# Sign sums of the second batch's heads taken two heads at a time, in a stack of four graph attention layers

## What was changed

For the second batch (maps 10 to 17) the sign sums of heads 10 and 11 are issued together after k = 5 of map 10, those of 12 and 13 after k = 5 of map 12, and so on; before, each head had its own group after k = 4 (after k = 2 in map 17). The second head of a pair has its signs in `mask_off`, which was needed only up to the `off_sums` of the first batch, and its sums in the other half of the PSUM bank. ScalarE makes the signs of head m + 1 in the iteration of head m; in the iteration of map 10 it makes those of head 10 first and then those of head 11. On VectorE the `head_scale` of map 17 stands right behind that map's last tile instead of in the next map. One small matmul more at the start touches the second half of the bank.

```diff
--- before.py
+++ after.py
@@ -77,8 +77,13 @@
 EARLY_SOURCES = T // 2
 
 
-SIGNS_AT = {FIRST_HEAD: 6, LAST_HEAD: 2}
+SIGNS_AT = {FIRST_HEAD: 6}
 SIGNS_MOSTLY_AT = 4
+
+
+
+PAIRS_FROM = FIRST_HEAD + H
+PAIR_AT = 5
 
 
 
@@ -202,8 +207,19 @@
         aux_a, aux_b = ps[:, 4:6, :], ps[:, 6, :]
         SUMS_BANK = 7
         SUMS = T * SQ
-        sums_ps = ps[:, SUMS_BANK, 0:SUMS]
-        totals_ps = ps[:, SUMS_BANK, SUMS:SUMS + H * 6]
+
+        def sums_ps(m):
+
+            lo = SUMS if m > PAIRS_FROM and (m - PAIRS_FROM) % 2 else 0
+            return ps[:, SUMS_BANK, lo:lo + SUMS]
+
+        def totals_ps(b):
+
+            return ps[:, SUMS_BANK, SUMS:SUMS + H * 6] if b == 0 else ps[:, 6, 0:H * 6]
+
+        def sign_of(m):
+
+            return mask_off if m > PAIRS_FROM and (m - PAIRS_FROM) % 2 else sign
         wa_ps = ps[:, 0, 0:2]
         wa_rest_ps = ps[:, 6, 2 * V2 + D + 2 * H:2 * V2 + D + 2 * H + 4]
         warm_ps = ps[:, 7, 0:P]
@@ -680,12 +696,14 @@
             def head_scale(m):
 
                 i, b, hd = m - FIRST_HEAD, batch_of(m), head_of(m)
-                dve.wait_ge(sign_used, T * (i + 1))
+
+                of = m + 1 if m >= PAIRS_FROM and (m - PAIRS_FROM) % 2 == 0 else m
+                dve.wait_ge(sign_used, T * (of - FIRST_HEAD + 1))
                 if hd == 0:
                     nc.vector.tensor_reduce(totals[:].rearrange("p h c -> p (h c)"),
-                                            totals_ps.rearrange("p (t w) -> p t w", w=3), AX_X, ALU.add)
-
-                nc.vector.transpose(sums_turned[:].rearrange("p t s -> p (t s)"), sums_ps).then_inc(sums_read, 1)
+                                            totals_ps(b).rearrange("p (t w) -> p t w", w=3), AX_X, ALU.add)
+
+                nc.vector.transpose(sums_turned[:].rearrange("p t s -> p (t s)"), sums_ps(m)).then_inc(sums_read, 1)
                 dve.wait_ge(sums_read, i + 1)
                 nc.vector.tensor_reduce(sums[:], sums_turned[:, :, 0:6].rearrange("p t (c w) -> p t c w", w=3), AX_X,
                                         ALU.add).then_inc(sums_added, 1)
@@ -878,6 +896,8 @@
                         head_work(m - 2)
                     if k == (FIRST_SCALE_AT if m == FIRST_HEAD + 1 else SCALE_AT) and m > FIRST_HEAD:
                         head_scale(m - 1)
+                    if m == LAST_HEAD and k == T - 1:
+                        head_scale(m)
             scale_values(LAST_HEAD + 1)
 
             l2_a, l2_b, l3_a, l3_b = range(LAST_HEAD + 1, MAPS)
@@ -886,7 +906,6 @@
                 if k == 0:
                     weigh(LAST_HEAD - 2)
                 if k == 2:
-                    head_scale(LAST_HEAD)
                     head_work(LAST_HEAD - 1)
                 if k == 3:
                     weigh(LAST_HEAD - 1)
@@ -1096,8 +1115,14 @@
                     if hd == 0:
                         act.wait_ge(weights_split, b + 1)
 
-                wait_for(act, sign_used, T * (i - 1) + k + 1)
-                nc.scalar.activation(sign[:, k, :], r_row[:, m % ROWS, :], ACT.Sign,
+                if m <= PAIRS_FROM:
+                    wait_for(act, sign_used, T * (i - 1) + k + 1)
+                else:
+
+                    act.wait_ge(sign_used, T * (i - 2) + k + 1)
+                    if m == PAIRS_FROM + 1:
+                        act.wait_ge(off_done, 4)
+                nc.scalar.activation(sign_of(m)[:, k, :], r_row[:, m % ROWS, :], ACT.Sign,
                                      bias=batch_cols[:, b, MINUS_Q, k, hd:hd + 1]).then_inc(sign_ready, 1)
 
             def tanh(m):
@@ -1152,14 +1177,21 @@
             scale_h(0)
             first_part(0)
             for m in range(FIRST_HEAD, LAST_HEAD + 1):
-                for k in range(TH):
-                    signs(m, k)
+
+                if m == PAIRS_FROM:
+                    for k in range(T):
+                        signs(m, k)
+                of = m if m < PAIRS_FROM else m + 1
+                if of <= LAST_HEAD:
+                    for k in range(TH):
+                        signs(of, k)
                 if m > FIRST_HEAD + 1:
                     tanh(m - 2)
                 if m == LAST_HEAD - 1:
                     exps(LAST_HEAD + 1)
-                for k in range(TH, T):
-                    signs(m, k)
+                if of <= LAST_HEAD:
+                    for k in range(TH, T):
+                        signs(of, k)
                 if m < LAST_HEAD:
                     scale_head_values(m + 1)
                 if m in (FIRST_HEAD + 1, FIRST_HEAD + 4):
@@ -1445,20 +1477,22 @@
 
                     if i == 0:
                         pe.wait_ge(acc_read, 2)
-                    wait_for(pe, sums_read, i)
+                    wait_for(pe, sums_read, i if m <= PAIRS_FROM else i - (m - PAIRS_FROM) % 2)
                     if hd == 0:
                         pe.wait_ge(weights_split, b + 1)
+                        if b == 1:
+                            pe.wait_ge(off_ready, 4)
                         for jt in range(T):
-                            nc.tensor.matmul(totals_ps, ones[:], weight_part[:, b, jt].rearrange("p h c w -> p (h c w)"),
+                            nc.tensor.matmul(totals_ps(b), ones[:], weight_part[:, b, jt].rearrange("p h c w -> p (h c w)"),
                                              start=(jt == 0), stop=(jt == T - 1), skip_group_check=True)
                 pe.wait_ge(sign_ready, T * i + k + 1)
-                sign_k = sign[:, k].rearrange("p (t n) -> p t n", n=P)
+                sign_k = sign_of(m)[:, k].rearrange("p (t n) -> p t n", n=P)
                 for quad in range(QUADS):
                     lo = quad * SQ
-                    last = nc.tensor.matmul(sums_ps[lo:lo + 6].rearrange("p (t n) -> p t n", n=SQ),
+                    last = nc.tensor.matmul(sums_ps(m)[lo:lo + 6].rearrange("p (t n) -> p t n", n=SQ),
                                             weight_part[:, b, k, hd].rearrange("p c w -> p (c w)"),
                                             sign_k[:, :, lo:lo + SQ],
-                                            start=(k == 0 and hd != 0), stop=(k == T - 1), skip_group_check=True)
+                                            start=(k == 0 and m != FIRST_HEAD), stop=(k == T - 1), skip_group_check=True)
                 last.then_inc(sign_used, 1)
 
             def project(m):
@@ -1479,6 +1513,7 @@
             pe.wait_ge(consts_made, 1)
             for _ in range(WARM_UP):
                 nc.tensor.matmul(warm_ps, ones[:], ones[:], start=True, stop=True)
+            nc.tensor.matmul(sums_ps(PAIRS_FROM + 1), ones[:], ones[:, 0:1].to_broadcast([P, SUMS]), start=True, stop=True)
             pe.wait_ge(w_loaded, 48)
             nc.tensor.matmul(wa_ps, w_out[:, 0, :], a_cols[:, 0, :], start=True, stop=True).then_inc(wa_done, 1)
             pe.wait_ge(ident_made, 1)
@@ -1557,6 +1592,7 @@
 
                         pe.wait_ge(ne_made, T)
                         pe.wait_ge(off_ready, 4)
+                        pe.wait_ge(sums_read, H + 1)
                         for jt in range(T):
                             count_neighbours(1, jt)
                     if m in (FEW_AT + 1, FEW_AT + 2) and k == 1:
@@ -1585,9 +1621,13 @@
 
                         pe.wait_ge(off_ready, 3)
                         off_sums(1, 1)
-                    if k == SIGNS_AT.get(m, SIGNS_MOSTLY_AT):
+                    if m < PAIRS_FROM and k == SIGNS_AT.get(m, SIGNS_MOSTLY_AT):
                         for j in range(T):
                             sign_sums(m, j)
+                    if m >= PAIRS_FROM and (m - PAIRS_FROM) % 2 == 0 and k == PAIR_AT:
+                        for of in (m, m + 1):
+                            for j in range(T):
+                                sign_sums(of, j)
                     if k == PROJECT_AT and i > 0:
 
                         if m == FIRST_HEAD + 2:
```

## The program it belongs to

```python
# x (16, 1024, 128), adj (1024, 1024) with 3% ones
h = jnp.maximum(_layernorm(x, axis=-1), 0.0)
x = x + _L1_gnn_ref(h, adj, W, a, avg_w, avg_b)

def _L1_gnn_ref(x, adj, W, a, avg_w, avg_b):
    hW = jnp.einsum('bnd,hde->hbne', x, W)              # 8 heads
    s1 = jnp.einsum('hbnd,hd->hbn', hW, a[:, :D, 0])
    s2 = jnp.einsum('hbnd,hd->hbn', hW, a[:, D:, 0])
    e = jax.nn.leaky_relu(s1[..., :, None] + s2[..., None, :], 0.2)
    e = jax.nn.softmax(e, axis=-1)                      # over all nodes
    att = jnp.where(adj > 0, e, -9e15)
    out_h = jax.nn.sigmoid(jnp.einsum('hbnm,hbmd->hbnd', att, hW))
    return jnp.einsum('hbnd,h->bnd', out_h, avg_w[0]) + avg_b[0]
```

## Baseline

| | |
|---|---|
| time, median of 3 runs | 441.46 us (440.03 to 442.11) |
| profiled execution, its own time | 441.92 us |
| its span, slowest core (all cores) | 440.1 us (435.1 to 440.1) |
| PE busy | 423.2 us, 96% |
| VectorE busy | 372.2 us, 85% |
| ScalarE busy | 261.5 us, 59% |
| L1353, products of the heads | 229.4 us |
| L1458, sign sums, 512 matmuls | 16.7 us |
| chain that ended last: PE, VectorE | 83%, 10% |

### One profiled run, no edit

The page is one execution under the profiler, slowest core; times in us unless marked ns, Lnnn a source line. Parts: engine busy times, 40 slices in busy tenths (PEclk is TensorE's granted clock), DMA queues, the critical chain, the costliest instruction groups (busy, mean ns, idle before and its releaser), DMA issues.

```text
span 440.1 us, 7032 instructions; the slowest of 8 cores (435.1 to 440.1 us)
## 1 busy us (share of the span) xinstructions
PE 423.2 (96%) x2684; PEld 274.2 (62%) x2684; DVE 372.2 (85%) x640; ACT 261.5 (59%) x412; POOL 74.3 (17%) x78
## 2 busy tenths in 40 slices
PE   7789989999999999999999999999999899999896
PEld 7679984445545455454554545555545478989796
DVE  4769789899989999686897998878988885989894
ACT  2657158599887886585866868668487022433300
POOL 2066242200000500000000200000600001715350
PEclk9889899999999999999999999999999999999999
DMA  4960002030320221302212033031110200000011
GB/s 135 264 212 3 0 5 95 2 96 3 95 97 1 95 51 47 100 6 90 54 45 96 4 96 96 2 95 45 52 50 4 81 13 1 2 1 1 1 49 48
DMA packets 9265, 24.58 MB, mean 56 GB/s; under 512 B 2320, under 2 KB 3088, under 8 KB 9232
## 3 DMA queue, kind: packets, MB, share of 16 engines
q1 hardware_dynamic: 8800, 24.00, 17.3%
q10 hardware_dynamic: 432, 0.14, 0.2%
HBM read 22.95 MB, written 1.18 MB: 55 GB/s over the span
## 4 chain that ended last, share of the span: by engine, by line
PE 83%; DVE 10%; DMA 2%; issue 2%; ACT 1%; DVEq 0%; SPq 0%; ACTq 0%
PE ps L1353 49%; PE ps L1361 14%; PE ps L1474 7%; DVE tiles L636 4%; PE ps L1458 3%; PE ps L1437 3%; PE ps L1254 2%; DMA tiles<-adj_t_in 1%; PE ps L1286 1%; DVE stats L516 1%; DMA x_all<-x_in 1%; PE ps L1235 1%; DVE x_all L678 1%; DVE work L676 1%; DVE h L542 1%
## 5 line engine op out<-in xcount | busy, mean ns | idle before, releaser
L1353 PE MATMUL ps<-tiles,v 128*128 128x512 f32 x512 | 229.4, 596 | 0.0
L636 DVE SCALAR_TENSOR_TENSOR tiles<-r_row,batch_cols,mask_gt 128x1024 f32<-128x1024 f32 x127 | 159.6, 1285 | 26.0 <-PE ps L1353 26.0
L1353 PEld LDWEIGHTS ps<-tiles,v 128*128 128x128 f32 x512 | 93.8, 190 | 105.3 <-issue 102.9
L1100 ACT ACTIVATE sign<-r_row,batch_cols 128x1024 bf16<-128x1024 f32 x128 | 136.1, 1137 | 30.9 <-PE ps L1458 28.8
L1361 PE MATMUL ps<-v,tiles 128*128 128x129 f32 x768 | 94.8, 283 | 1.9 <-DVE tiles L636 1.8
L1361 PEld LDWEIGHTS ps<-v,tiles 128*128 128x128 f32 x768 | 91.5, 198 | 4.4 <-DVE tiles L636 2.7
L406 POOL TENSOR_TENSOR rstd<-var_eps,minus_half 128x8 f32<-128x8 f32 x8 | 17.5, 2182 | 187.4 <-DVE var_eps L527 187.4
L1474 PEld LDWEIGHTS ps<-w_heads,work_t 128*128 128x128 f32 x256 | 30.8, 192 | 9.5 <-issue 9.5
L1108 ACT ACTIVATE z<-ps 128x1024 f32<-128x1024 f32 x15 | 15.4, 1024 | 35.8 <-issue 24.2
L1088 ACT ACTIVATE v<-h,batch_cols 128x128 f32<-128x128 f32 x120 | 36.5, 390 | 0.0
L636 DVE SCALAR_TENSOR_TENSOR tiles<-r_row,q,mask_gt 128x1024 f32<-128x1024 f32 x28 | 35.8, 1308 | 0.1
(11 more groups left out here) (150 smaller groups left out, 338.7 us busy)
## 6 DMA issues: line engine op xcount, KB each, us to landing
scale_row<-scales_d SPq DMA_DIRECT2D x16, 512.0 KB, 4.0
r_row<-row_exps_d SPq DMA_DIRECT2D x15, 512.0 KB, 4.9
tiles<-adj_t_in SPq DMA_DIRECT2D x8, 512.0 KB, 12.6
scales_d<-scale_t SPq DMA_DIRECT2D x64, 1.0 KB
out<-x_all SPq DMA_DIRECT2D x4, 256.0 KB, 2.2
x_all<-x_in SPq DMA_DIRECT2D x2, 256.0 KB, 3.7
x_all<-x_in SPq DMA_DIRECT2D x1, 512.0 KB, 9.5
off<-w_out_in SPq DMA_DIRECT2D x1, 512.0 KB, 15.7
```

The lines of the kernel that those rows point to most:

```text
L636: nc.vector.scalar_tensor_tensor(tiles[:, k, :], r_row[:, m % ROWS, :], q_j, mask[:, k, :], ALU.max, ALU.mult).then_inc(tile_ready, 1)
L1100: nc.scalar.activation(sign[:, k, :], r_row[:, m % ROWS, :], ACT.Sign, bias=batch_cols[:, b, MINUS_Q, k, hd:hd + 1]).then_inc(sign_ready, 1)
L1353: last = nc.tensor.matmul(acc_t(m, half), v[:, m % 2, k, 0:D], tiles[:, k, half * HALF:(half + 1) * HALF], start=(k == 0), stop=(k == T - 1))
```

## Forecast, written ahead of the run

TensorE was taken to bound the layer where the change acts, without a gap until map 17. The terms -1.2 + 0.8 + 1.2 gave +0.8 us, less perhaps 0.3: 442.0 us forecast, range 440.0 to 443.8.

## On the chip

Slower: a run takes 0.63% more time than it did.

The changed kernel took 444.12 us (443.53 to 444.48) against 441.69 us of the kernel before on the same chip (440.03 to 442.93): a ratio of 1.0063, 95% interval 1.0046 to 1.0080, so it is slower, and above the range that was given.

The account below looks back on a forecast made before the run.

Parts of the forecast that it names:

- A group of sign sums fewer saves 0.3 us: 0.19 for the changeover behind it, 0.1 for filling.: Second batch, sign sums on TensorE: four groups fewer were to save 4 x 0.3 = 1.2 us.
- The tanh of map 8 will be waited for, 0.8 us.: Map 10: ScalarE ends this tanh at 220.95 us, TensorE needs it at 220.2; a new wait of about 0.8 us, once.
- Map 17 gives nothing back: VectorE's chain sets its end, and starts later, 1.2 us lost there.: Map 17: the last head's sums move ahead of map 16's end, so VectorE's chain starts later; 1.2 us lost.
- the way to the other side: Maps 10 and 17: tanh in time, VectorE's chain 1.6 us shorter, time 439.5 us; faster by over 0.5% had chance 0.09.
- +0.8 us, less perhaps 0.3: Whole kernel: -1.2 saved on groups, +0.8 tanh wait, +1.2 lost in map 17; perhaps 0.3 of the saving counted already.
- The clock.: Whole kernel: the forecast had no term for TensorE's clock; its sum held only saved work, waits and a later chain.

## Looking back

### Why the prediction was wrong

The main cause of the result: the change makes everything behind map 17 about 1.0 us later and the wait in map 17 itself 1.06 us longer, and with that TensorE's granted clock falls to 1.2 GHz for a few us on more cores, which costs another 1.3 to 1.8 us where it happens. Measured: +2.4 us (441.69 to 444.12, ratio 1.0063); in the traces six of eight cores fell late in the changed kernel and none in the kernel before; the mean clock of the cores is 0.9906 against 0.9947, and 50% of them stand at 0.988 or less against 2% (both figures of the kernel before are from its executions beside the experiments). That lateness with no longer wait brings such falls was shown in the kernel before by issuing one product of 0.86 us again: about 2 us more (ratio 1.0041) and a clock of 0.9930.

- **"A group of sign sums fewer saves 0.3 us: 0.19 for the changeover behind it, 0.1 for filling."** Right where nothing else stood in the way. Between the sums of map 10 and map 12 the distance fell from 34.80 to 34.50 us, from map 12 to 14 from 36.26 to 35.97. The Trainium skill, page "TensorEngine Tiling (Array Packing)", section "Key Properties", says that changing the tiling mode drains TensorE; the sign sums write 6 rows in each of four quadrants between full-size products, and the trace is in keeping with it: eight passes behind a group took 3.63 us instead of 3.44. No run here tells a drain from other causes of the 0.19 us.
- **"The tanh of map 8 will be waited for, 0.8 us."** Right. Twelve sign tiles stood ahead of it, TensorE was idle 0.63 us and the next group came 0.89 us later. (From the figures used the tanh ends at 220.91 us and not at 220.95; nothing hangs on it.) With four signs ahead of it instead, the idle time was gone.
- **"Map 17 gives nothing back: VectorE's chain sets its end, and starts later, 1.2 us lost there."** Right, and near in size: with the group saved, the stretch from the sums of map 16 to the projection in map 17 was to lose 0.9 us and lost 0.77. From the last tile of map 17 to the projection it took 11.84 us before and 11.73 after; TensorE's wait went from 1.26 to 2.32 us. Moving the head scale ahead within the same chain of VectorE hardly changed its length. So the way to the other side, a chain shorter by 1.6 us and a time of 439.5, did not come.
- **The sum, "+0.8 us, less perhaps 0.3".** Without the clock it was +1.0. One term was missing: maps 11, 13 and 15 have no sign sums now, and in map 15 TensorE came to a point where it needs the row maximum of the next layer before VectorE had it. It sat idle for 0.29 us, and between the sums of map 14 and map 16 0.54 us were lost against the 0.3 us saved. Against it stand 0.3 us that came back in layer 2, where a wait of 0.26 us for VectorE's normalised rows was no longer there.
- **The clock.** This is the step that failed. The prediction added up waits and saved work and put the cost of TensorE's clock at nothing, without a reason; the page of the kernel before shows it full from 100 us on. The runs showed in its place falls that come with a shift of 0.86 to 1.0 us. A fall in the last 90 us makes them 91.0 to 91.5 us long instead of 89.7, and the measured +2.4 us is the +1.0 us above and this. A result slower by over 0.5% had been given a chance of 0.11.

Which part of the clock's loss is due to the longer wait, and which to lateness alone? Falls right behind map 17 came only where the wait there was 2.32 or 2.33 us: on 5 of the 16 traced cores of two such kernels, on none of 8 where it was 2.15 or 2.16, and on none of 40 cores of five kernels that waited 1.26 or 1.27 us. Falls in layer 3 came with waits that no edit changed: on none of 16 cores of the two kernels that were not later (the kernel before, and the one with both waits mended), on 18 of 48 cores of the other six. At about the same lateness the mean clock was 0.9906 in the changed kernel, 0.9923 with only the wait in map 17 lengthened, 0.9930 with only work added. So both play a part, and a lateness of 0.86 us with no more waiting gives over a third of the drop in the mean clock ((0.9947 - 0.9930) / (0.9947 - 0.9906) = 0.41). With the tanh put first the wait of 2.33 us was there, but 0.9 us earlier, and the clock was 0.9940.

Why lateness matters: behind the same waits of 1.70, 0.24 and 0.45 us in layer 3 the same 16 matmuls took 3.68 us on one core and 2.02 on another, and the traces show what parts the two. All changes of a core's clock lie on a regular grid of times of its own. Of 64 traced cores of eight kernels the 18 that fell in layer 3 had the 1.70 us wait end 1.50 to 2.17 us behind a time of that grid, and none of the other 46 had. In the kernel before the eight cores lie at 0.26 to 1.32 us, just ahead of the place that hurts; 0.86 to 1.0 us more moves part of them into it, and with 1.72 us of added work four of eight were already past it, at 2.36 to 3.09. Behind map 17 the longer wait counts too, again at one place only: five of 24 cores with a wait of 2.15 to 2.33 us stood there and fell, and ten with a wait of 1.26 or 1.27 us stood there and did not. That the place decides is read from the traces; why this place hurts stays open.

The Trainium skill, page "TensorE: Matmul & The Clock Gate", section "What's actually happening", says that the activity window behind the clock is free-running and does not start with the kernel. The traces agree: the clock first rises 4.7 to 8.0 us after a core's start, and the grid lies differently on each core.

The same section has the clock go down after an idle window. What the cores did before it fell here was to wait 2.3 us, or 1.7, 0.2 and 0.5 us with short matmuls between, within a stretch that was otherwise busy.

### What to carry to other kernels

Where a kernel with short waits near its end is timed by the slowest of eight cores, a change of 1 us far ahead of them can cost or give about 2 us; compare the granted clock of all cores and executions, and judge the change by cores of equal clock before explaining its time. A small shift of late work is a trial of its own: added work, with no wait changed, tells whether the time answers to the shift alone. When work is grouped to save changeovers, look up what the producer's new order pushes back (here one tanh behind eight more sign tiles) and whether the stretch that loses the work was bound by another engine: there nothing is saved, and what is moved ahead of it comes on top. Taking the gain meant keeping the pairs where TensorE was the limit and mending the one wait: that kernel took 440.38 us against 441.27.

### What was not expected of the hardware

- Clock falls behind waits of 1.70 us. In six kernels with the same waits in layer 3 the clock there went to half on 18 of 48 traced cores, in two others on none of 16. (In the last few us, behind 433 us, the clock also fell on one traced core of the kernel before and on four of the one with both waits mended; these are not counted.)
- The place decides. The 18 cores that fell had the wait's end 1.50 to 2.17 us behind a time of the grid on which all their clock changes lie, and no other core had.
- The slowest core did not follow the added work. Issuing one product of 0.86 us more cost about 2 us, issuing it twice 1.5 us; the two intervals overlap, but proportion would ask for about 4. The mean clock was the same (0.9930 and 0.9928), but with twice the work fewer cores had three falls (10% instead of 24%). The mean of the eight cores did follow it: 1.5 and 2.3 us longer, the work and 0.6 us each time. Mending a wait of 0.9 us gave back about 2 us.
- Each late fall cost its core 1.3 to 1.8 us in the changed kernel: 89.7 us from the projection on without, 91.0 to 91.5 us with one.
